# Adding the states of a gated recurrence to the residual once per chunk of eight steps, from a ring of eight

### What does this kernel compute?

```python
def _L0_cond_ref(video, seq, W_z, U_z, C_z, b_z, W_r, U_r, C_r, b_r, W, U, C, b):
    ...
    def step(h, xs):
        xzt, xrt, xht = xs
        z = jax.nn.sigmoid(xzt + h @ U_z + vz)
        r = jax.nn.sigmoid(xrt + h @ U_r + vr)
        hh = jnp.tanh(xht + r * h @ U + vh)
        h_new = (1.0 - z) * h + z * hh
        return (h_new, h_new)
...
x = x + _L0_cond_ref(cond_1024, x, ...)   # recurrence, changed here
x = x + _L1_cond_ref(x, cond_1024, ...)   # gates and cumulative sums
x = x + _L2_cond_ref(x, ...)              # second recurrence
x = x + _L3_cond_ref(x, cond_1024, ...)   # experts
```

### What was edited?

The float32 states stand in eight slots in place of two. Step u of a chunk reads the slot of the step before (slot 7 for u = 0) and writes slot u. The per-step add of a 128x16 state into X is gone; at u = 7 one add takes the eight states into the chunk's 128x128 columns of X. The wait ahead of `x1_hi` stands where it was.

```diff
--- before.py
+++ after.py
@@ -146,7 +146,7 @@
             .rearrange("p g (j s) -> p g j s", s=5)[:, :, :, 0]
         cells = sb("cells", [P, K * B, 5])
         gf_sum, o_sum = sb("gf_sum", [P, 2 * K, B]), sb("o_sum", [P, K, B])
-        hs32, hs16 = temp(4 * K * B).rearrange("p (i j s) -> p i j s", i=2, s=2), sb("hs16", [P, K * B, 2], F16)
+        hs32, hs16 = temp(2 * CH * K * B).rearrange("p (i j s) -> p i j s", i=CH, s=2), sb("hs16", [P, K * B, 2], F16)
         h32 = sb("h32", [P, 2, K * B])
         zeros, eps, mark = sb("zeros", [P, T]), sb("eps", [P, 1]), sb("mark", [P, 8])
         tcell = sb("tcell", [P, K * B])
@@ -843,7 +843,7 @@
             def chunk0(t0, c):
                 for u in range(CH):
                     t = t0 + u
-                    h, new = hs32[:, u % 2, :, 1], hs32[:, (u + 1) % 2]
+                    h, new = hs32[:, u - 1 if u else CH - 1, :, 1], hs32[:, u]
                     dve.wait_ge(r_sig, t + 1)
                     nc.vector.tensor_tensor(rhh[:, :], gr[:, :], h, ALU.mult).then_inc(rh_hi_ready, 1)
                     nc.vector.tensor_tensor(rh32, gr[:, :], h, ALU.mult).then_inc(rh_32_ready, 1)
@@ -860,9 +860,10 @@
                     fma(flat3(new)).then_inc(h_32_ready, 1)
                     dve.wait_ge(h_32_ready, t + 2)
                     nc.vector.tensor_tensor(hl_, new[:, :, 1], hs16[:, :, 1], ALU.subtract).then_inc(h_lo_ready, 1)
-                    xs = X[:, :, bass.ds(t * B, B)]
-                    nc.vector.tensor_tensor(xs, xs, halves(new[:, :, 1]), ALU.add).then_inc(x1_added, 1)
                     if u == CH - 1:
+                        xs = X[:, :, bass.ds(t0 * B, CC)].rearrange("p k (t b) -> p k t b", b=B)
+                        nc.vector.tensor_tensor(xs, xs, hs32[:, :, :, 1].rearrange("p t (k b) -> p k t b", k=K), ALU.add)\
+                            .then_inc(x1_added, CH)
                         dve.wait_ge(x1_added, t + 1)
                     between(u, 1, t0, c)
```

### What does the profiler show before the change?

The page is one execution under the profiler, slowest core; times in us unless marked ns, Lnnn a source line. Parts: engine busy times, 40 slices in busy tenths (PEclk is TensorE's granted clock), DMA queues, the critical chain, the costliest instruction groups (busy, mean ns, idle before and its releaser), DMA issues.

```text
span 1308.0 us, 60200 instructions
## 1 busy us (share of the span) xinstructions
PE 1119.3 (86%) x24262; PEld 1013.5 (77%) x24262; DVE 1062.1 (81%) x5474; ACT 606.5 (46%) x2722; POOL 67.4 (5%) x138
## 2 busy tenths in 40 slices
PE   5888889888888898861599989999989999989974
PEld 5777778777777787751498878898878899879964
DVE  4777887777787878778788878889878888868878
ACT  2344444444444444440355545565545565545641
POOL 0000000000000000000000000000000000000026
PEclk8555555555555555555598989999989999989988
DMA  5000000000000000000000000000000000000002
GB/s 178 28 26 24 24 19 18 24 25 24 24 24 24 12 24 24 21 22 1 2 4 3 3 4 3 3 3 3 3 4 3 3 3 4 3 4 3 3 4 63
DMA packets 10092, 22.63 MB, mean 17 GB/s; under 512 B 1976, under 2 KB 4160, under 8 KB 9920
## 3 DMA queue, kind: packets, MB, share of 16 engines
q1 hardware_dynamic: 9920, 20.22, 5.3%
HBM read 18.12 MB, written 2.10 MB: 15 GB/s over the span
## 4 chain that ended last, share of the span: by engine, by line
PE 69%; DVE 18%; ACT 6%; issue 5%; DMA 1%; SPq 0%; DVEq 0%
PE bank L356 23%; PE bank L515 13%; PE bank L524 12%; PE bank L335 9%; PE bank L485 5%; PE bank L479 5%; DVE hs L756 4%; ACT pre L624 3%; DVE early L1022 1%; DVE X L1138 1%; DVE cells L979 1%; DVE rh_hi L848 1%; DVE pre L770 1%; DVE pre L908 1%; DVE pre L921 1%
## 5 line engine op out<-in xcount | busy, mean ns | idle before, releaser
L524 PE MATMUL bank<-Sh,early 128*128 128x256 f16 x1136 | 233.4, 277 | 27.3 <-DVE early L1022 27.3
L515 PE MATMUL bank<-early,Sh 128*128 128x128 f16 x2272 | 238.5, 224 | 3.2 <-DVE early L958 3.0
L356 PE MATMUL bank<-hs,early 128*128 128x8 f16 x4096 | 187.1, 169 | 53.9 <-DVE hs L756 51.2
L356 PEld LDWEIGHTS bank<-hs,early 128*128 128x128 f16 x4096 | 149.2, 105 | 94.1 <-DVE hs L756 89.9
L515 PE MATMUL bank<-early,Sl 128*128 128x128 f16 x1136 | 210.2, 224 | 0.0
L515 PEld LDWEIGHTS bank<-early,Sh 128*128 128x128 f16 x2272 | 187.3, 100 | 4.9 <-DVE early L958 3.5
L677 ACT ACTIVATE early<-bank,eb1s 128x128 f32<-128x128 f32 x568 | 170.6, 360 | 36.4 <-PE bank L515 32.6
L664 ACT ACTIVATE cell_buf<-gf_sum 128x32 f32<-128x32 f32 x256 | 66.8, 261 | 256.7 <-DVE gf_sum L969 256.7
L479 PE MATMUL bank<-h_parts,Sl 128*128 128x8 f16 x3072 | 152.3, 167 | 36.3 <-DVE h_parts L992 28.3
L479 PEld LDWEIGHTS bank<-h_parts,Sl 128*128 128x128 f16 x3072 | 123.1, 97 | 63.0 <-DVE h_parts L992 43.7
L524 PE MATMUL bank<-Sl,early 128*128 128x256 f16 x568 | 157.2, 277 | 0.0
(11 more groups left out here) (146 smaller groups left out, 2427.7 us busy)
## 6 DMA issues: line engine op xcount, KB each, us to landing
stage<-in_split SPq DMA_DIRECT2D x32, 384.0 KB, 3.2
X<-in_xT SPq DMA_DIRECT2D x4, 512.0 KB, 8.2
out<-rows_last SPq DMA_DIRECT2D x16, 128.0 KB, 2.3
pre<-in_w SPq DMA_DIRECT2D x1, 768.0 KB, 4.3
pre<-in_c SPq DMA_DIRECT2D x1, 768.0 KB, 6.8
pre<-in_u SPq DMA_DIRECT2D x1, 768.0 KB, 7.2
early<-in_eb SPq DMA_DIRECT2D x1, 640.0 KB, 3.8
stage<-in_split SPq DMA_DIRECT2D x1, 256.0 KB, 2.7
```

Source lines behind the costliest of these rows:

```text
L356: last = nc.tensor.matmul(psum[:, m, :], w[:, gate, k, m * P:(m + 1) * P], a[:, k * B:(k + 1) * B], start=False, stop=False, skip_group_ch ...
L515: last = nc.tensor.matmul(out_, w[:, m, cols], x[:, h, k, :], start=k == 0 and n == 0, stop=k == K - 1 and n == 2)
L524: last = nc.tensor.matmul(acc, part[:, s % 2, j, :], w[:, m, f * D:(f + 1) * D], start=f == 0 and n == 0, stop=False, skip_group_check=True)
```

### How fast was the old version?

| | us |
|---|---|
| median of 3 runs | 1310.65 (1310.64 to 1313.97) |
| profiled execution, own time | 1310.08 |
| its span | 1308.0 |
| PE busy | 1119.3 (86%) |
| PE weight loads busy | 1013.5 (77%) |
| DVE busy | 1062.1 (81%) |
| ACT busy | 606.5 (46%) |
| last rh_hi of the first recurrence starts at | 578.5 |

### Did it help?

The kernel needs nearly the same time, 0.24% more.

| | before | after |
|---|---|---|
| median of 20 runs | 1311.59 us (1309.37 to 1315.37) | 1314.87 us (1313.23 to 1316.96) |
| ratio after / before, 95% interval | | 1.0024 [1.0017, 1.0032], about +3.1 us |
| profiled execution, own time | 1310.08 us | 1316.26 us |
| its span | 1308.0 us | 1314.2 us |
| DVE busy, instructions | 1062.1 us, 5474 | 1043.8 us, 5250 |

By the medians the kernel is slower by 0.24%, in the range forecast. But where the trace puts the time is not where the prediction put it: the two traces lie 0.85 us apart when the second recurrence starts, and 6.15 us when it ends, in code that the change doesn't touch.

The account below looks back on a forecast made before the run. The first recurrence's chain, 2.18 us a step, was taken as the bound. Back-edge delay of 1.5 to 3.1 us, perhaps some tenths back, plus 0.1 to 0.2 at stage end: about +1.8 on 1310.65, so 1312.4 us, range 1309.0 to 1315.5.

Parts of the forecast that it names:

- the per-step add frees next to nothing: First recurrence: the add holds nobody up; removing it from seven steps in eight frees about 0.09 us idle issue per step.
- the tightest ordinary step: First recurrence, step with the 0.55 us reciprocal behind the add: even there rh_hi starts 0.22 us behind gr, as without reciprocal.
- the long add: 128x128 add at chunk end, 0.11 to 0.22 us longer; whole delay enters the chain at the back edge, some 14 times.
- the end of the stage: End of the first recurrence: adds 0.1 to 0.2 us.
- The sum of +1.8 us: Whole kernel: all terms together, about +1.8 us on 1310.65 us; within 0.3% given 0.83.
- The strongest way to the other side: Loop's head: removing address work of eight slices returns perhaps 14 x 0.3 us, kernel 1306.5 us; faster by over 0.3%: 0.07.

Follow-up runs that it names:

- the ring of eight alone: The kernel before with eight state slots in place of two, the add of every step kept; 1309.51 us, ratio 0.9997 [0.9987, 1.0007].
- the delay between the recurrences: The kernel before with a 128x256 scan and copy into unused memory ahead of the scans between the recurrences; 1310.03 us, ratio 0.9995.

### Why the prediction held, and what it missed

The main cause of the slowdown is not the wide add. It is that the change takes 56 instructions (42 adds and 14 address computations, the loop's body counted once) out of VectorE's queue ahead of the second recurrence, and so moves that recurrence's work under places where the queue stops for 0.28 to 0.7 us with nothing to wait for. With 56 small memsets at the start of the changed kernel, where VectorE idles anyway, the loss was gone: ratio 1.0002 [0.9993, 1.0011] to the kernel before, in place of 1.0024 and 1.0029 without them. With 72 memsets at the start of the kernel before, and nothing of the change, it took 1.0030 [1.0019, 1.0040] of its time, about 3.9 us more. So most of the 3.1 to 3.8 us is the place of the instructions: 2.8 to 3.5 us by the medians' ratios of the first of these comparisons, with intervals of about 1 us to either side. The first recurrence, on which the whole forecast rested, adds 0.85 us in one trace of the changed kernel and 0.24 us in the other.

Point by point:

- That the per-step add frees next to nothing: right for the reciprocal steps, where rh_hi comes 0.22 us after gr with and without the add. Taking the add away shortened no such step.
- That the tightest ordinary step was the reciprocal one: wrong. In the step after a chunk boundary VectorE makes the low half of a weight piece, 0.42 us, and before, that instruction started 0.45 us after the low half of the state; without the add it starts 0.30 us after it. The step went from 2.218 to 2.180 us, 28 times, a gain of 1.1 us that the sum didn't have. This belongs to the edit and not to the place of the instructions: with 72 memsets ahead of the kernel before, the step took 2.218 us as without them, and the one over the loop's back edge 2.269 in place of 2.273.
- That the long add is exposed at the loop's back edge: right. The step there went from 2.273 to 2.366 us. The forecast was 0.11 to 0.22 us a pass, and it measured 0.09, 13 times and in sum 1.2 us. The add itself took 0.29 us, the low end of the 284 to 393 ns of its likes.
- That the end of the stage adds 0.1 to 0.2 us: right, 0.14 us (0.71 at the last rh_hi, 0.85 at the start of the second recurrence).
- The sum of +1.8 us came out as +0.85 and +0.24 us in the part of the kernel it was made for; its known terms, 1.2 less 1.1 and 0.14 more, give 0.3, and the rest changed between two executions of the same kernel. The total of 3.1 us was reached by a term that the prediction left out: it took untouched code for unchanged time. That is the failed step. That the measured time lies in the range is luck as far as the mechanism goes: the range was wide enough for an unknown of this size.
- The strongest way to the other side, address work at the loop's head that would go away: not seen. From the start of the high half to rh_hi it is 0.48 us in place of 0.52, 0.04 us a pass and not 0.3.

How a stop becomes time: in most steps of the second recurrence VectorE has a little room, and a stop of 0.3 us at step 5, 9 or 14 of a tile costs 0.14 to 0.15 us (step 37 takes 2.33 us with it and 2.19 without). In the first three steps of a tile VectorE has a sum over X to make besides, and its chain has no room: step 50 takes 2.58 us with the stop and 2.21 without. The changed kernel has its stops at steps 0, 2 and 9 of a tile, the one before at 5 and 14. In the kernel before with 72 memsets, whose second recurrence is 3.3 us longer, the steps 0 took 1.5 us more in sum, the steps 2 took 2.0, the steps 9 took 0.6, and the steps 5, 7 and 14 gave back 0.9.

The granted clock plays a part that is less clear. At the start of some tiles it falls from 1.00 to near half, once TensorE has been idle at the tile's end, and the second step then takes 3.3 to 4.2 us in place of 2.3 to 2.8. Which tiles these are changes with the execution, and every kernel has some: four second steps took over 3.3 us in the trace of the kernel before, four and seven in the two of the changed kernel, three in that of the kernel before with 72 memsets, whose second steps are together 0.3 us shorter, so there the stops alone carry the loss. Only the fall at step 161 kept to the place of the instructions: it is in the four traces of the slower kernels (the change twice, the one that adds six states at once and two singly, before with 72 memsets) and in none of the four others. The clocks of all executions say more. Of those with the first recurrence at the upper level, 30 of 57 had a mean granted clock of 0.984 or 0.985 in the kernels with the time of before (before, the ring of eight alone, the delay between the recurrences, the change with 56 memsets), and none of 38 in the slower ones, which reached 0.981 at most. So in the slower kernels the clock is low for longer; by what link a stop at one place makes it fall at another is open.

What the stops are: they go with the loading of instructions, by the traces. Every stop that kept its place in the queue, 54 in seven of the eight traces, has 63 or 64 instructions more than a multiple of 128 ahead of it, and 0.15 to 0.92 us after the end of each starts a packet of 8 KiB on a DMA queue whose kind the profile calls "instruction"; there are only 41 to 44 such packets in the some 635 us of the second recurrence. Behind the stops at steps 30, 110 and 190, which are in all traces and move with the work, the next one starts 1.75 us later or more. What the queue does in the stop itself is not seen. These are the DMA queues of that kind in the kernel before (packets, MB, share of 16 engines' span):

```profile
q8 instruction: 122, 2.00, 0.7%
q14 instruction: 50, 0.41, 0.1%
```

Not every such place of the queue shows a stop: in the kernel with a scan and a copy put between the recurrences, two instructions further on, there is none. The Trainium skill, "Runtime: NRT & Kernel Launch", section "Instruction fetch mechanics", says that an engine's instructions are fetched in blocks of 16 KiB, 256 instructions, that crossing into a block is mostly hidden, and that a taken branch out of the window stalls. The traces agree with it only in part: the stops go by place in the instruction stream, but VectorE's come at half that distance, 128 instructions and 8 KiB, also in the midst of loop bodies, and are not hidden, with 0.28 to 0.7 us each.

Left open: whether the two parts add up exactly, since the delay put between the recurrences (start 0.81 us later, total ratio 0.9995 [0.9982, 1.0007]) also shifted the instructions behind it by two. Why the back edge step is slower with the 56 memsets (2.403 us in place of 2.366) was not followed up, nor why one trace of the changed kernel has 0.006 us more in every second step of the first recurrence and the other has not.

### What carries over to other kernels?

A change that adds or removes instructions on a queue also moves all that comes behind it on that queue. Where a looped stage behind the change turns slower or faster by some tenths of a per cent with the same instructions and durations, look in its timeline for idle time ended by "issue" that lies at fixed steps, and compare the steps of both kernels. Before a small gain or loss is put down to the edit, restore the count of instructions with harmless ones where the engine idles; here that took the measured loss from 3.1 us to 0.3 us (interval -0.9 to +1.4). The count includes address computations, which the busy times leave out.

### What was not expected of the hardware?

- VectorE's queue stops 0.28 to 0.7 us at places that lie 128 instructions apart (959, 1087 and 1215 instructions ahead of them in the changed kernel), and an 8 KiB packet of instructions starts to load within 0.92 us of the end of each. A shift of the second recurrence by 56 instructions was worth about 3 us of 1311; two kernels 128 instructions apart have their stops at the same steps.
- In the first recurrence the profiled execution of before had the granted clock at 0.50 (1.2 GHz) throughout and that of after at 1.00 (2.4 GHz); both levels occur in either kernel. The ordinary step took 2.18 us at either, with TensorE busy 88.44 of 100 us at the lower level and 88.25 at the higher, as these windows of after and then of before show. From the first rh_hi to the last, kernels with the add in every step took 558.23 and 558.34 us at the lower level and 558.01 and 558.10 at the higher: this chain of 8-column products gains 0.2 us of 558 from the higher clock, so the clock of that stage is next to no part of the difference.

```profile
200.00:300.00 100.00, 88.25 (x2088) 1.00 0.07 20
```

```profile
200.00:300.00 100.00, 88.44 (x2090) 0.50 0.07 20
```

- The step after the chunk boundary was tighter than the one with the longest side instruction. Ahead of its 0.42 us instruction VectorE idles 0.16 us by "issue" in the kernel before, and with the add and its address computation gone that instruction starts 0.15 us sooner behind the low half; which of the two held it was not tested.
